# A shifted, group-normalised blur added to its input: ScalarE's order of frames and squares made different for large and small units

## The edit

In a large (even) unit ScalarE now writes the second frame before it reads the next unit's mean, and puts the next unit's first two squares between the second frame and the third. In a small (odd) unit it reads the mean and takes the first square between the first frame and the second, the second square between the second frame and the third, and the last square behind the third. So ScalarE's loop goes over pairs of units. The word that describes the next tile's frame is loaded, and the next slot worked out, right behind the copy of a window, ahead of the wait for it and of the column of zeros. For that, the column's number is moved to a register of its own. In VectorE's table of windows and its tree of branches the sixteen kinds of windows are numbered the other way round: the smallest window is now 0.

```diff
--- before.py
+++ after.py
@@ -292,17 +292,21 @@
 
             entry = act.alloc_register("entry")
             slot = act.alloc_register("slot")
+            column = act.alloc_register("column")
 
             def load_fill(n):
                 act.reg_load(entry, fills[0:1, bass.ds(n, 1)])
 
-            def fill_frame(u, i):
+            def fill_frame(u, i, last=False):
+
 
                 word = act.snap(entry, min_val=0, max_val=(len(SIDES) << EDGE_BITS + ROW_BITS) - 1)
-                column = (word & (1 << EDGE_BITS) - 1).with_bounds(min_val=LEFT - 1, max_val=PITCH - 1)
+                act.reg_mov(column, word & (1 << EDGE_BITS) - 1)
+                edge = act.snap(column, min_val=LEFT - 1, max_val=PITCH - 1)
                 row = (word >> EDGE_BITS) & (1 << ROW_BITS) - 1
                 rows_kind = act.snap(word >> EDGE_BITS + ROW_BITS)
-                source = act.snap(act.snap(slot, min_val=0, max_val=(SLOTS - 1) * PIX) + row * W)
+                base = act.snap(slot, min_val=0, max_val=(SLOTS - 1) * PIX)
+                source = act.snap(base + row * W)
                 target = act.snap(row * PITCH + PAD * PITCH)
                 first = isinstance(u, int) and u == 0 and i == 0
                 done = None if first else act.snap(u * UT + i)
@@ -319,14 +323,13 @@
                         ACT.Identity, bias=fill_mean[:, i:i + 1]).then_inc(frame_copied, 1)
 
                 choose(act, rows_kind, 0, len(SIDES), emit)
+                if not last:
+                    load_fill(u * UT + i + 1)
+                    act.reg_mov(slot, (base + PIX) % (SLOTS * PIX))
                 act.wait_ge(frame_copied, act.snap(u * UT + i + 1))
-                nc.scalar.activation(frame_v[:, PAD:PAD + H, bass.ds(column, 1)],
+                nc.scalar.activation(frame_v[:, PAD:PAD + H, bass.ds(edge, 1)],
                                      zeros.unsqueeze(1).to_broadcast([P, H, 1]),
                                      ACT.Copy).then_inc(frame_ready, 1)
-
-            def next_fill(u, i):
-                load_fill(u * UT + i + 1)
-                act.reg_mov(slot, act.snap(act.snap(slot, min_val=0, max_val=(SLOTS - 1) * PIX) + PIX) % (SLOTS * PIX))
 
             def sum_means(u):
                 act.wait_ge(sums_ready, u + 1)
@@ -357,23 +360,28 @@
                 nc.scalar.activation(var, var_ps[:, :, 0], ACT.Identity, bias=eps,
                                      scale=1.0 / GROUP_N).then_inc(var_ready, 1)
 
-            def unit_of(u, ahead=True, first=False):
+            def unit_of(u, large, ahead=True, first=False):
 
                 fill_frame(u, 0)
-                next_fill(u, 0)
                 variances(u, first)
-                if ahead:
+                if large:
+
+                    fill_frame(u, 1)
                     sum_means(u + 1)
-                fill_frame(u, 1)
-                next_fill(u, 1)
-                if ahead:
                     means(u + 1)
                     square(u + 1, 0)
-                fill_frame(u, 2)
+                    square(u + 1, 1)
+                elif ahead:
+                    sum_means(u + 1)
+                    means(u + 1)
+                    square(u + 1, 0)
+                    fill_frame(u, 1)
+                    square(u + 1, 1)
+                else:
+                    fill_frame(u, 1)
+                fill_frame(u, 2, last=not ahead)
                 if ahead:
-                    next_fill(u, 2)
                     means_to_fill(u + 1)
-                    square(u + 1, 1)
                     square(u + 1, 2)
 
             act.reg_mov(slot, 0)
@@ -383,11 +391,12 @@
             means_to_fill(0)
             for i in range(UT):
                 square(0, i, first=(i == 0))
-            unit_of(0, first=True)
+            unit_of(0, large=True, first=True)
             act.addr_align(256, max_nops=0)
-            with act.Fori(1, UNITS - 1) as u:
-                unit_of(u)
-            unit_of(UNITS - 1, ahead=False)
+            with act.Fori(0, UNITS // 2 - 1) as pair:
+                unit_of(act.snap(2 * pair + 1), large=False)
+                unit_of(act.snap(2 * pair + 2), large=True)
+            unit_of(UNITS - 1, large=False, ahead=False)
 
         @block.vector
         def _(dve):
@@ -453,7 +462,10 @@
             chained(V.scalar_tensor_tensor(fills[:, :], kind[:, :, 1], float(1 << EDGE_BITS + ROW_BITS),
                                            edge[:, :, 0], ALU.mult, ALU.add))
             KIND, TO, FROM = range(3)
-            V.scalar_tensor_tensor(parts[:, KIND], kind[:, :, 1], float(len(SIDES)), kind[:, :, 0], ALU.mult, ALU.add)
+
+            chained(V.scalar_tensor_tensor(edge[:, :, 0], kind[:, :, 1], float(len(SIDES)), kind[:, :, 0],
+                                           ALU.mult, ALU.add))
+            V.tensor_scalar(parts[:, KIND], edge[:, :, 0], -1.0, float(len(SIDES) ** 2 - 1), ALU.mult, ALU.add)
             V.scalar_tensor_tensor(parts[:, TO], start[:, :, 1], float(W), start[:, :, 0], ALU.mult, ALU.add)
             chained(V.scalar_tensor_tensor(edge[:, :, 1], window[:, :, 1], float(PITCH), window[:, :, 0],
                                            ALU.mult, ALU.add))
@@ -537,7 +549,7 @@
                 dve.reg_mov(slot, (base + PIX) % (SLOTS * PIX))
 
                 def emit(code):
-                    ky, kx = divmod(code, len(SIDES))
+                    ky, kx = divmod(len(SIDES) ** 2 - 1 - code, len(SIDES))
                     rows, cols = SIDES[ky], SIDES[kx]
                     most = (PAD + MOST[ky]) * PITCH + LEFT + MOST[kx]
                     smooth_tile(rows, cols, src.with_bounds(min_val=1, max_val=most),
```

## The program it belongs to

```python
def _displace(x, offset):
    off_px = offset * SCALE
    off_int = lax.stop_gradient(jnp.round(off_px))
    sub = off_px - off_int
    ...
    shifted = x[:, ch[:, None, None], iyc[:, :, None], ixc[:, None, :]]
    shifted = shifted * mask[None]
    ...
    kern = jnp.exp(-(kx * kx + ky * ky) / (2.0 * SIGMA * SIGMA))
    kern = kern / kern.sum(axis=(1, 2), keepdims=True)
    ...
    out = lax.conv_general_dilated(shifted, kern_c[:, None, :, :], window_strides=(1, 1), padding='SAME', feature_group_count=C, ...)
    return out

x = x + _L0_conv_ref(_gn(x), L0_conv_offset)
```

## Baseline

| | before |
|---|---|
| median of three | 1102.96 us (1101.12 to 1103.66) |
| profiled execution | 1103.31 us, span 1101.1 us |
| granted TensorE clock | 0.879 of full speed |
| VectorE busy | 835.1 us (76%) |
| TensorE busy | 831.8 us (76%) |
| ScalarE busy | 660.6 us (60%) |
| GpSimd busy | 375.1 us (34%) |
| transfers | 403.08 MB, mean 366 GB/s, best of 40 slices 432 GB/s |
| chain that ended last | DVE 41%, PE 16%, DMA 14%, issue 10%, ACT 8%, POOL 5% |

### Its profile

How to read it: one execution, slowest core, us unless ns; L and a number is a source line. 1 busy time by engine, 2 the same in 40 slices (tenths; PEclk the granted TensorE clock), 3 DMA queues, 4 the chain that set the end, 5 groups by cost and what they waited for, 6 DMA issues and landing times.

```text
span 1101.1 us, 9789 instructions
## 1 busy us (share of the span) xinstructions
PE 831.8 (76%) x2176; PEld 398.2 (36%) x2176; DVE 835.1 (76%) x566; ACT 660.6 (60%) x547; POOL 375.1 (34%) x332
## 2 busy tenths in 40 slices
PE   6976976788787798769848887788898787788810
PEld 2432433333343343324424443343344343343310
DVE  8198696976958768696784979788788849659685
ACT  0564546556477574766556666666566574767771
POOL 3123332536321323242732334342325317223212
PEclk9998998989799899889869999998988899788955
DMA  9737979899899798989799999999999996998937
GB/s 372 316 144 273 428 310 397 356 375 387 332 400 432 296 429 328 410 329 402 332 347 430 405 405 427 417 430 407 432 410 427 352 430 265 402 427 343 382 156 301
DMA packets 27819, 403.08 MB, mean 366 GB/s; under 512 B 3216, under 2 KB 3216, under 8 KB 3216
## 3 DMA queue, kind: packets, MB, share of 16 engines
q1 hardware_dynamic: 27792, 402.71, 89.1%
HBM read 201.38 MB, written 201.33 MB: 366 GB/s over the span
## 4 chain that ended last, share of the span: by engine, by line
DVE 41%; PE 16%; DMA 14%; issue 10%; ACT 8%; POOL 5%; ACTq 3%; DVEq 2%; SPq 0%; POOLq 0%
PE sum_ps L246 15%; DMA xs<-x_dram 11%; DVE xs L515 9%; DVE xs L518 9%; DVE smooth L511 8%; DVE smooth L506 7%; DVE xs L521 7%; ACT frame L316 6%; DMA out_dram<-xs 3%; POOL small L212 2%; POOL small L216 2%; ACT unused L349 1%; ACTq L297 1%; ACTq L316 1%; DVEq L506 1%
## 5 line engine op out<-in xcount | busy, mean ns | idle before, releaser
L246 PE MATMUL sum_ps<-xs,bands 128*128 128x512 f32 x1024 | 500.2, 645 | 27.8 <-DMA xs<-x_dram 27.8
L349 ACT ACTIVATE unused<-xs,small 128x4096 bf16 (+1 forms) x96 | 356.1, 3709 | 20.7 <-ACT small L342 7.6
L506 DVE SCALAR_TENSOR_TENSOR smooth<-frame,xs 128x1700 f32 (+5 forms) x96 | 163.6, 1704 | 213.0 <-ACT frame L323 167.9
L246 PE MATMUL sum_ps<-xs,halves 128*128 128x512 f32 x512 | 251.2, 648 | 73.5 <-DMA xs<-x_dram 73.5
L246 PEld LDWEIGHTS sum_ps<-xs,bands 128*128 128x128 f32 x1024 | 207.4, 208 | 271.5 <-issue 265.9
L316 ACT ACTIVATE frame<-xs,small (+1 forms) x96 | 223.3, 2326 | 111.9 <-DVE smooth L511 109.6
L212 POOL TENSOR_TENSOR small<-small 128x3 f32<-128x3 f32 x32 | 56.2, 1755 | 682.9 <-ACT small L357 682.9
L515 DVE SCALAR_TENSOR_TENSOR xs<-smooth,small,xs 128x1700 f32 (+5 forms) x96 | 163.6, 1704 | 26.0 <-POOL small L224 23.4
L246 PEld LDWEIGHTS sum_ps<-xs,halves 128*128 128x128 f32 x512 | 104.0, 208 | 219.5 <-issue 125.2
L511 DVE SCALAR_TENSOR_TENSOR smooth<-frame,xs,smooth 128x1700 f32<-128x1700 f32 (+5 forms) x96 | 163.6, 1704 | 9.7 <-DVE smooth L506 5.5
L518 DVE SCALAR_TENSOR_TENSOR xs<-smooth,small,xs 128x594 f32 (+9 forms) x96 | 159.8, 1665 | 3.4
(11 more groups left out here) (80 smaller groups left out, 259.6 us busy)
## 6 DMA issues: line engine op xcount, KB each, us to landing
xs<-x_dram SPq DMA_DIRECT2D x96, 2048.0 KB, 14.7
out_dram<-xs SPq DMA_DIRECT2D x96, 2048.0 KB, 12.1
smooth<-offset_dram SPq DMA_DIRECT2D x1, 48.0 KB, 4.1
```

The costliest lines, as they stand in the source:

```text
L246: last = nc.tensor.matmul(sum_ps[:, :], (FIRST, SAME, SECOND)[i], slot_px(n, c * BANK, (c + 1) * BANK), start=(i == 0 and c == 0), stop=(i ...
L349: nc.scalar.activation(unused[:, :], xs[:, bass.ds(n % SLOTS * PIX, PIX)], ACT.Square, bias=neg_mean[:, i:i + 1], accum_out=squares[:, i:i ...
L506: V.scalar_tensor_tensor(sm, frame_window(-1), side_w[:, bass.ds(n, 1), 0], frame_window(0), ALU.mult, ALU.add).wait_op(frame_ready, done_ ...
```

## Timing with the edit

Run time went down by 3.7%.

| | before | after |
|---|---|---|
| median | 1102.04 us (1097.93 to 1103.66, 4 runs) | 1060.34 us (1058.16 to 1062.44, 4 runs) |
| ratio to before, 95% interval | | 0.9627 (0.959 to 0.9664) |
| span of the profiled execution | 1101.1 us | 1055.9 us |
| mean transfer rate | 366 GB/s | 382 GB/s |

The change made the kernel 41.7 us faster.

A forecast was written before the change was run, and what follows sets the result against it. No engine was held to be full; a cycle through loads, TensorE, ScalarE and VectorE bound the kernel. At most 3.7 + 1.5 = 5.2 us a pair, taken as 3 us over 15 pairs, 45 us, gave 1058 us, range 1035 to 1092.

The forecast's parts named there:

- a second large frame: Large units: the second frame no longer stands behind the next unit's mean, freeing VectorE's 1.55 us wait before its second tile.
- a square in idle time of the small units: Small units: a square put into ScalarE's idle time before the second frame draws the next large unit's first frame forward 3.7 us.
- the larger of the two terms: Small units: a square in ScalarE's idle time before the second frame, up to 3.7 us a pair.
- the priced half: Large units: the second frame goes ahead of the mean, freeing 1.55 us of VectorE's wait before its second tile.
- The unpriced half: Large units: one square less stands before the next unit's first frame; no size given.
- the step that failed: Small units: a square in ScalarE's 3.79 us idle time before the second frame gains about 3.7 us; without idle time, nothing.
- The numbering: VectorE's tree of branches: reversed tile codes move fractions of a microsecond per tile, either way.
- The brake: All pairs: 3 us taken instead of at most 5.2, as some lack idle time and transfers come nearer their best rate.
- The danger named: Small tiles' frames a square later, large units' third frame waiting for a late mean: 1118 us; chance of slower 0.12.

## Review

### Why the prediction was right on the time, and where its sum was not

1. **The time.** Forecast were 1058 us, between 1035 and 1092; measured were 1060.34 us, 41.7 us less than before (ratio 0.9627, 0.959 to 0.9664). The sum behind it was 3 us for each of 15 pairs of units, 45 us, made of a second large frame (up to 1.5 us a pair) and a square in idle time of the small units (up to 3.7 us a pair), cut down by judgement. That it fell 3 us from the measured gain is in good part luck: the larger of the two terms gave nothing by itself, and two terms that the sum had at nothing gave 14 to 15 and 8 to 11 us, as the next points show.

2. **The main cause.** The new order of ScalarE's work carries most of the gain: by itself, without the early words and the new numbering, it took the kernel from 1102.7 to 1069.6 us. It works as a pair. In the large units alone it gave 20 us (1082.8 us); in the small units alone it lost 2.3 us (1105.0 us); the small units' part gave 13 us only on top of the large units' part.

3. **The large units: the priced half held, the other half was unpriced.** The prediction named that the second frame would no longer stand behind the mean, priced at 1.5 us a pair, and said that one square less would stand before the next unit's first frame, which it did not price. The two together gave 20 us over 15 pairs, 1.3 us a pair, by themselves, and another 13 us with the small units' part beside them. The unpriced half: with only the second square put back behind the third frame, the changed kernel took 1075.4 instead of 1060.3 us. Two things stand behind that square. ScalarE writes the small unit's first frame behind it; and TensorE's last sum for the mean of the next unit comes after the matmuls of the variances, which wait for the last square. These matmuls waited 99.9 us for squares in the trace of before, 18.7 us in that of the changed kernel, and 55.5 us with the one square put back, and VectorE's idle time before the small units' second tiles, whose frames come behind the mean, rose from 54.3 to 73.8 us by it. In the trace of before the matmuls stood still 6.54 and 2.53 us for two squares at one such turn, and the mean began at 506.19 us, 9.8 us after the small unit's first frame at 496.42 us; at the same turn after the change it is 6.9 us (474.69 to 481.59 us). The Trainium skill says as much of queues (PSUM — Partial Sum Buffer, section "Engine vs sequencer instructions"): ScalarE's, VectorE's and GpSimd's queues are strictly first in, first out, and TensorE's matmuls start in program order; the trace agrees at this turn, where the last sum started at 497.44 us, right behind the variances' matmuls. The priced half, the second frame ahead of the mean, wasn't run by itself. An estimate for it is 19 to 22 us over 15 pairs beside the small units' new order, near the 1.5 us a pair of the prediction: the kernel with the small units' order alone (1105.0 us) and the changed kernel with the late square (1075.4 us) differ by it and by the early words, worth 8 to 11 us. But it did not come as the prediction read it, as a wait of VectorE before the large units' second tiles: that wait was 1.55 us in the pair that it was read from, 16.2 us over 15 pairs, and 10.7 us after the change. What the frame fills is ScalarE's own wait for the mean in the large units, 87.6 us before and 22.5 us after.

4. **The small units: the step that failed.** The prediction priced a square in ScalarE's idle time before the second frame at up to 3.7 us a pair, as a gain of its own, and made it the larger term. Run alone it made the kernel 2.3 us slower. That idle time was read from one pair (3.79 us); it is over 3 us in only four of the 15 pairs, nil in nine, and 1.4 us on average. Where it is nil, VectorE runs out of work soon after the mean is read (0.9 us after it at one such turn), and the mean's round trip and a square then come before the frame it waits for. The order of the small units alone made the four pairs 7 us shorter in all and the nine 9.3 us longer. VectorE's idle time before the second small tile went from 30 to 66 us over 15 pairs, and with another 7 us before the second large tile and 6 us before later passes it ate what was saved before the next large unit (89 to 39 us). The prediction had said of such pairs that nothing is gained and a round trip of 1.5 us is laid open; it had the square behind that round trip at nothing there, and no loss in its sum. Only beside the large units' order, where the mean came 7.6 us behind the small unit's first frame instead of 8.7 us (pairs 2 to 15), does it turn out well: 13 us, with 51 us before the second small tile and 34 us before the next large unit.

5. **The early words: left out of the sum.** The prediction gave them no price. Alone they took the kernel to 1091.6 us, 11 us less, and on top of the order they gave 8 to 10 us (1069.6 to 1061.8 us). Loading the next tile's word and working out the slot ahead of the column of zeros removes gaps of 0.2 to 1.4 us behind that column; the gap of 0.2 us ahead of it stays in the main. The rows of before had them as idle time of ScalarE with the releaser "issue", 18.1, 17.1 and 13.1 us at three lines, which could have been a term of the sum. With the words alone VectorE's idle time before the large units' first tiles fell from 89.2 to 66.3 us over 15 pairs, and that before their second tiles rose from 16.2 to 26.6 us.

6. **The numbering: rightly left out of the sum.** The prediction held the reversed window kinds for fractions of a microsecond per tile, either way, without a row for it; over 96 tiles that could have been tens of microseconds. With the old numbering the changed kernel took 1061.8 us, within the noise of 1060.3 us, so it is under some 0.02 us a tile.

7. **The brake: right in kind.** The prediction took 3 us instead of its full 5.2 us a pair partly because transfers would come near their best rate. Of the 16 pairs four, the ninth to the twelfth, took 238.4 us before and 239.6 us after, with the transfer engines busy all the time and moving 418 GB/s before and 426 GB/s after; in every kernel that was run, in whatever order, these four took 238.4 to 241.7 us. The gain of the first eight pairs is 32.3 us, 4.0 us each, and that of the next three after the full stretch 13.5 us, 4.5 us each. The Trainium skill puts the ceiling of the 16 transfer engines at 435 GB/s (DMA: Bandwidth & Descriptors, section "Where 436 GB/s comes from"), which the trace's best slice of 432 GB/s comes close to; the same section holds about 358 GB/s, one core's half of its HBM stack's rate, for what binds transfers between HBM and SBUF. With one core at work, as here, the measurement decides: 426 GB/s over 239 us.

8. **The danger named: real in one half, and outweighed.** The prediction's way to a slower time was that small tiles get their frames a square later and that the third frame of large units waits for a late mean. The first happened: VectorE's idle time before the second small tile grew by 25 us over 15 pairs in the changed kernel. It did not win, since 62 us went away before the large units' first tiles. The second hardly did: before the large units' third tiles it was 6.0 us before and 7.7 us after.

### What to carry to other kernels

When an engine serves two customers in one queue, ask of each moved item who waits behind it on every engine, also through another engine's queue: here a square moved ahead of a frame brought the next mean forward, because TensorE's sums stood behind the variances. Price reorderings together and not each by itself, as here the small units' part lost 2 us alone and gave 13 us beside the large units' part. Look at an idle time in every pair before it is multiplied by their number: one that was 3.79 us in one pair was 1.4 us on average. Count "issue" gaps of an engine as a term of the sum wherever that engine is the one waited for, and look for stretches in which the transfers are full already, since a better order gave nothing there.

### What the runs showed of the hardware that was not expected

With the register work moved ahead of it, a small ScalarE instruction starts before the one in front is over by its record: the column of zeros starts at 504.04 us and takes 0.33 us, and the copy of three means behind it starts at 504.21 us. In the kernel before, with the register work behind the column, the same copy at the same turn starts at 509.84 us, 0.25 us after the column's end. Over the whole trace it is 0.2 to 1.4 us after the end there, and 0.17 us ahead of it with the early words, 31 times out of 31.
